# Two layers of attention on one core: q's first rows loaded mid-pipeline, a first score that waits for one bank, a root table asked for ahead, and layer 0's v evacuated and transposed sooner

## What was changed

In layer 0, the evacuation of v's first three projected chunks goes ahead of the normalising of the second image. SyncE issues two of the four `k_b` copies of each chunk in ScalarE's stead. TensorE's first four transposes of v wait only for 27 convolution steps of 36 (all of q and k's, and v's first half), and VectorE copies each of these four out inside its loop over the split's chunks.

In layer 1, q's rows 0 and 1 are read back after the fifth chunk's stores are issued. The first row's first bank pair waits for every use of the banks but the last, the second pair for the last. ScalarE runs one small root on a constant in the stretch where it waits for the group norm, and `add_normed` of the image's second half is moved behind `first_root(0)` and behind `bias_x(0)`.

```diff
--- before.py
+++ after.py
@@ -322,9 +322,12 @@
                 sp.wait_ge(z_out, 16 * 2 * CT + 16 * CT)
                 sp.wait_ge(help_full, 18)
                 for c in range(4):
-                    sp.wait_ge(lo_done, c + 1)
                     cols = slice(c * NB, (c + 1) * NB)
                     half = slice(c * CH, (c + 1) * CH)
+                    sp.wait_ge(unit_op, 2 * c + 2)
+                    for r in range(2, 4):
+                        sp.dma_start(k_b[r * REST:r * REST + TAIL, 0, cols], hi[HALF + REST:KR, c % 2, :]).then_inc(split_in[c % 2], 16)
+                    sp.wait_ge(lo_done, c + 1)
                     for dst, src in ((k_a[HD:2 * HD], lo[HALF:KR]), (q_a[2 * HD:P], lo[0:REST])):
                         sp.dma_start(dst[:, 0, cols], src[:, c % 2, :]).then_inc(split_in[c % 2], 16)
                     for r in range(4):
@@ -469,7 +472,7 @@
                     for dst, src in ((q_a[0:HD], hi[0:HD]), (q_a[HD:2 * HD], hi[0:HD]), (k_a[0:HD], hi[HALF:KR]),
                                      (k_a[2 * HD:P], hi[HALF:HALF + REST])):
                         act.dma_start(dst[:, 0, cols], src[:, c % 2, :]).then_inc(split_in[c % 2], 16)
-                    for r in range(4):
+                    for r in range(2):
                         act.dma_start(k_b[r * REST:r * REST + TAIL, 0, cols], hi[HALF + REST:KR, c % 2, :]).then_inc(split_in[c % 2], 16)
 
                 def evac_far(c):
@@ -520,6 +523,9 @@
                 square(0)
                 square(1)
                 evac_sums(0)
+                act.wait_ge(w_in[1], 48)
+                for c in range(3):
+                    evac_project(1, c, 9)
                 act.wait_ge(gn1_pow, 3)
                 for t in range(CT):
                     act.activation(shift1[:, t:t + 1], away1[:, t:t + 1], ACT.Copy, scale=gy1[:, t:t + 1]).then_inc(gn1_op, 1)
@@ -527,9 +533,6 @@
                 for t in range(CT):
                     act.activation(xin[:, CT + t, :], xin[:, CT + t, :], ACT.Identity,
                                    bias=shift1[:, t:t + 1], scale=gy1[:, t:t + 1]).then_inc(z1_made, 1)
-                act.wait_ge(w_in[1], 48)
-                for c in range(3):
-                    evac_project(1, c, 9)
                 evac_project(1, 3, CONV_OPS)
                 evac_project(1, 4, CONV_OPS)
                 square(2)
@@ -628,8 +631,10 @@
                                         pad[:, c * ROWS + dy:(c + 1) * ROWS + dy, dx:dx + WW],
                                         start=(tap == 0), stop=(tap == TAPS - 1))
                     ins.then_inc(far_full, 1)
-                pe.wait_ge(conv_op, CONV_OPS * 2)
+                pe.wait_ge(conv_op, CONV_OPS + TAPS)
                 for q in range(8):
+                    if q == FAR - 1:
+                        pe.wait_ge(conv_op, CONV_OPS * 2)
                     if q == FAR:
                         pe.wait_ge(far_out, 8 - FAR)
                     transpose_v(q, uses.next())
@@ -933,13 +938,14 @@
                 conv_half(1, vv, 1, 0, 14, range(6, TAPS))
                 unit(0)
                 conv_half(1, vv, 1, 1, 18, range(1), ROWS)
+                dve.wait_ge(vt_set, 2)
                 for c in range(4):
                     low(c)
                     if c < 3:
                         unit(c + 1)
                     conv_half(1, vv, 1, 1, 18, range(1 + 2 * c, 3 + 2 * c), ROWS)
-                dve.wait_ge(vt_set, 2)
-                for q in range(8):
+                    evac_vt(c, uses.next())
+                for q in range(4, 8):
                     evac_vt(q, uses.next())
 
                 def even(i):
@@ -1071,6 +1077,7 @@
         gst = sb("gst", [CP, 5, CT])
         mhalf = sb("mhalf1", [P, KT])
         eps2 = sb("eps2", [CP, 1])
+        warm = sb("warm", [CP, 1])
         neg = sb("neg", [P, NQ, QB])
         o_vb = vb[0:CP, :].rearrange("p (s t n) -> p s t n", s=NQ, t=CT)
         o_neg = neg[0:CP, :, :].rearrange("p s (t n) -> p s t n", t=CT)
@@ -1223,18 +1230,9 @@
                             sp.dma_start(q_dram[r0 + C:r0 + 2 * P, cols],
                                          qst[CP - MORE:CP, s, part, 1, :]).then_inc(q_out[s], 16)
 
-                    for c in range(NCH):
-                        place_k(c)
-                        if c >= 2:
-                            store_q(c - 2)
-                    store_q(NCH - 2)
-                    store_q(NCH - 1)
-                    for s in range(2):
-                        sp.wait_ge(q_out[s], 4 * 16 * NCH // 2 * (b + 1))
-
-                    def load_q(row, s):
-
-                        sp.wait_ge(s_full, b * USE + PRO + NQ * (row - 1))
+                    def load_q(row, s, first=False):
+                        if not first:
+                            sp.wait_ge(s_full, b * USE + PRO + NQ * (row - 1))
                         sp.dma_start(qs[:, s, :, :], q_dram[:, bass.ds(row * P, P)].rearrange("(t p) n -> p t n", p=P)
                                      ).then_inc(qs_in[s], 16)
 
@@ -1268,10 +1266,18 @@
                                     store(t - 2, s)
                                 load_res(t, s, first and b == 0)
 
+                    for c in range(NCH):
+                        place_k(c)
+                        if c >= 2:
+                            store_q(c - 2)
+                        if c == 4:
+                            sp.wait_ge(q_out[0], 4 * 16 * (NCH // 2 * b + 1))
+                            load_q(0, 0, True)
+                            load_q(1, 1, True)
+                    store_q(NCH - 2)
+                    store_q(NCH - 1)
                     for s in range(2):
-                        sp.wait_ge(k_in[s], 6 * 16 * NCH // 2 * (b + 1))
-                    load_q(0, 0)
-                    load_q(1, 1)
+                        sp.wait_ge(q_out[s], 4 * 16 * NCH // 2 * (b + 1))
                     load_q(2, 0)
                     slot(0, 0, True)
                     slot(1, 1, True)
@@ -1383,17 +1389,21 @@
                         act.activation(xg[:, t, cols], xg[:, t, cols], ACT.Identity, scale=gst[:, 2, t:t + 1],
                                        bias=gst[:, 1, t:t + 1]).then_inc(xg_made, 1)
 
+                    act.wait_ge(stat, (STAT + NCH) * b + NCH + 2)
+                    act.activation(warm[:, :], eps2[:, :], ACT.Abs_reciprocal_sqrt, bias=eps2[:, 0:1], scale=2.0)
                     add_normed(0, 0)
                     add_normed(0, 1)
-                    add_normed(1, 0)
                     square_dev(0)
-                    add_normed(1, 1)
                     for i in range(NCH + 2):
                         if i >= 2:
                             high_v(i - 2)
                         if i < NCH:
                             first_root(i)
+                            if i == 0:
+                                add_normed(1, 0)
                             bias_x(i)
+                            if i == 0:
+                                add_normed(1, 1)
                         if 1 <= i <= NCH:
                             high_q(i - 1)
                         if i + 1 < NCH:
@@ -1613,7 +1623,7 @@
                             pe.wait_ge(qs_in[s], 16 * (RB // 2 * b + j + 1))
                         if h == 0:
                             if first and c < 2:
-                                pe.wait_ge(s_free, b * PRO + 2 + PRO)
+                                pe.wait_ge(s_free, b * PRO + 2 + PRO - 1 + c)
                             else:
                                 pe.wait_ge(s_taken, NQ * (RB * b + row) + c - 1)
                         cols = slice(u * CH, (u + 1) * CH)
```

## The program it belongs to

```python
def _L0(x, w_qkv, b_qkv, w_dw, b_dw, w_proj, b_proj, temperature):   # x: (2, 192, 64, 64)
    qkv = einsum('bchw,oc->bohw', x, w_qkv) + b_qkv
    qkv = depthwise_conv_3x3(qkv, w_dw) + b_dw
    q, k, v = split(qkv)                    # 4 heads of 48 channels, 4096 positions
    q, k = l2norm(q), l2norm(k)
    attn = softmax(einsum('bhdn,bhdm->bhnm', q, k) * temperature)
    out = einsum('bhnm,bhdm->bhdn', attn, v)
    return einsum('bchw,oc->bohw', out, w_proj) + b_proj

def _L1(x, ln_w, ln_b, Wq, Wk, Wv, w1, w2):
    xn = layernorm_over_channels(x) * ln_w + ln_b       # tokens: (2, 4096, 192)
    Q, K, V = xn @ Wq.T, xn @ Wk.T, xn @ Wv.T
    S = einsum('bnd,bmd->bnm', Q, K)
    attn = (e1 * softmax(S) + e2 * square(relu(S))) / (e1 + e2)    # e = exp(w)
    return einsum('bnm,bmd->bnd', attn, V) + x

x = x + _L0(groupnorm(x), ...)
x = x + _L1(groupnorm(x), ...)
```

## The kernel as it stood

| | |
|---|---|
| median of 3 runs | 3410.62 us (3407.66 to 3412.9) |
| profiled execution | 3413.54 us, span 3411.8 us, mean granted clock 0.969 |
| PE busy | 3197.9 us (94%) |
| ACT busy | 2204.5 us (65%) |
| DVE busy | 1903.0 us (56%) |
| POOL busy | 934.1 us (27%) |

### Its profile

One profiled execution on the slowest core, in us unless ns is written; L12 is line 12 of the kernel. 1 busy time (PEld: TensorE's weight loads), 2 busy tenths in 40 slices (PEclk: granted clock), 3 DMA queues, 4 the chain that ended last, 5 costly groups with the idle time before them and its releaser, 6 DMA issues. The chain is left out here.

```text
span 3411.8 us, 47896 instructions
## 1 busy us (share of the span) xinstructions
PE 3197.9 (94%) x16354; PEld 1276.1 (37%) x16354; DVE 1903.0 (56%) x2461; ACT 2204.5 (65%) x2428; POOL 934.1 (27%) x485
## 2 busy tenths in 40 slices
PE   3799999999999999999999778999999787999998
PEld 1222222322223222222222234555555344555555
DVE  6551347431553525375111165888888555888886
ACT  5256556566555665565666524988888256888886
POOL 1002021020020210210200001666666213666665
PEclk7799999999999999999999979999999888999999
DMA  5312113111132021210200042677777824777777
GB/s 151 85 33 61 46 34 72 45 38 50 32 84 54 14 60 43 60 49 26 58 11 10 18 121 81 123 143 144 143 144 143 142 90 100 143 142 142 142 142 134
DMA packets 685382, 286.20 MB, mean 84 GB/s; under 512 B 602416, under 2 KB 644144, under 8 KB 682608
## 3 DMA queue, kind: packets, MB, share of 16 engines
q1 hardware_dynamic: 680400, 275.65, 38.0%
q10 hardware_dynamic: 4800, 8.26, 1.1%
HBM read 85.99 MB, written 34.21 MB: 35 GB/s over the span
## 5 line engine op out<-in xcount | busy, mean ns | idle before, releaser
L437 ACT ACTIVATE prob<-ps_s,cur 128x1024 f32<-128x1024 f32 x1024 | 1085.4, 1111 | 723.1 <-PE ps_s L652 722.0
L665 PE MATMUL ps_a<-prob,vt 128*64 128x512 f32 x4096 | 993.3, 606 | 0.0
L1623 PE MATMUL ps_s<-kst,qs 128*128 128x512 f16 x2560 | 640.4, 383 | 29.4 <-DMA qs<-q_scratch 18.8
L1319 POOL TENSOR_TENSOR p_lo<-gp,p_hi 128x1024 f16<-128x1024 f32 x256 | 550.6, 2161 | 399.6 <-ACT p_hi L1453 394.5
L1636 PE MATMUL ps_o<-v_hl,at_hi 128*128 128x384 f16 x2048 | 548.6, 329 | 33.6 <-DMA at_lo<-p_lo 33.3
L646 PE MATMUL ps_s<-q_a,k_a 128*128 128x512 f16 x2048 | 534.7, 383 | 4.2 <-issue 2.2
L1636 PE MATMUL ps_o<-v_hl,at_lo 128*128 128x192 f16 x2048 | 505.5, 248 | 0.0
L665 PEld LDWEIGHTS ps_a<-prob,vt 128*64 128x64 f32 x4096 | 248.7, 136 | 409.7 <-issue 409.0
L1890 DVE TENSOR_SCALAR_CACHE_REDUCE neg<-ps_s,mix 128x1024 f32<-128x1024 f32 x256 | 327.3, 1278 | 132.5 <-PE ps_s L1623 131.3
L1623 PEld LDWEIGHTS ps_s<-kst,qs 128*128 128x128 f16 x2560 | 245.1, 99 | 257.1 <-issue 31.4
L646 PEld LDWEIGHTS ps_s<-q_a,k_a 128*128 128x128 f16 x2048 | 132.5, 97 | 543.4 <-ACT prob L437 471.4
(11 more groups left out here) (226 smaller groups left out, 2728.9 us busy)
## 6 DMA issues: line engine op xcount, KB each, us to landing
z<-z_scratch SPq DMA_DIRECT2D x80, 384.0 KB, 3.8
sq<-rn_scratch SPq DMA_DIRECT2D x14, 768.0 KB, 10.8
qs<-q_scratch SPq DMA_DIRECT2D x64, 128.0 KB, 2.8
rden<-den_scratch SPq DMA_DIRECT2D x64, 96.0 KB, 2.2
o_scratch<-o_s SPq DMA_DIRECT2D x64, 96.0 KB, 1.9
res_scratch<-xg SPq DMA_DIRECT2D x4, 1536.0 KB, 7.3
q_scratch<-qst SPq DMA_DIRECT2D x32, 192.0 KB, 2.4
res<-res_scratch SPq DMA_DIRECT2D x64, 96.0 KB, 2.2
```

Of the source, the lines that this page charges most:

```text
L437: act.activation(prob[:, a % PR, :], ps_s[:, a % 2, :], ACT.Exp, bias=cur[:, slot:slot + 1], scale=1.0 / SPLIT).then_inc(exped, 1)
L665: ins = pe.matmul(ps_a[h * HALF:(h + 1) * HALF, j % 2, :], vt[:, slot, m, :], prob[:, a % PR, h * CH:(h + 1) * CH], start=(m == 0), stop=( ...
L1319: pool.tensor_tensor(p_lo[:, cols], prob[s][:, cols], p_hi[:, cols], ALU.subtract).then_inc(lo_made[c], 1)
L1623: ins = pe.matmul(ps_s[:, c % 2, h * CH:(h + 1) * CH], qs[:, s, qt, :], kst[:, ktile, cols], start=(t == 0), stop=(t == len(terms) - 1))
```

## A guess before measuring

The prediction took three serial openings, where TensorE waits for a chain of other engines, to set the time saved: 3410.6 - 12.0 + 3.2 - 2.8 - 3.2 = 3395.8; it predicted 3395.5 us, range 3388 to 3403.

## Measured

Change in run time: -0.46%.

The changed kernel took 3395.46 us in the median of 6 runs (3390.69 to 3399.81); the kernel before took 3411.10 us in 6 runs (3407.66 to 3413.41). The ratio is 0.9954, with a 95% interval of 0.9942 to 0.9966: 15.6 us less, 0.46%. The forecast was 3395.5 us.

What follows compares the result with a forecast made beforehand.

Steps and rivals of the forecast that it cites:

- the hand-over: Layer 1, q's store and read-back to the first score: it can start near 2114.4, 6.0 us less per image, 12 us for both.
- The clock's share: Layer 1's first score: a shorter idle of TensorE may keep its clock up, up to 2 us per image.
- The root's table: Layer 1's first root: it waited 0.53 us for TensorE, so the table's load was hidden and fetching it ahead brings nothing.
- The moved normalising of the residual: Layer 1, 2.08 us now ahead of the second square, with 0.47 us to spare: about 1.6 us more per image, 3.2 in all.
- V's evacuation ahead of the normalising: Layer 0: with three evacuations ahead, the normalising ends near 83 and v's convolution starts 2.8 us sooner.
- The rest of layer 0: Layer 0's transposes of v: four of eight pieces left after the last tap, half of 7.06 us falls away, 3.2 us net.
- VectorE's block: Layer 0's split loop: VectorE blocks for some us until TensorE's convolutions end, eating what ScalarE's lighter issuing gives.

## Looking back

### Why the prediction was right in its number, and wrong in two of its steps

**The main cause.** The kernel became 15.6 us faster mainly because, in layer 1's two images, the first score no longer waits for q's way out to DRAM and back. With this part of the change alone the kernel took 3398.81 us against 3412.37, 13.6 us less. TensorE's first score used to begin 7.55 and 7.35 us after VectorE began the last low part of q (the second half of q's split into 16-bit parts, its last step before the store); now it begins 1.42 and 1.43 us after it. The forecast for this step was 6.0 us per image; the starts moved by 6.13 and 5.92 us. It worked out as a serial chain does: the read-back was issued at 2117.80 us, behind the stores of all eight chunks, and is now issued at 2074.34 us (image 0), as the first row of queries needs the first chunk alone. The loop behind the hand-over started sooner by what was saved and kept it.

**The clock's share, named but left out of the forecast's sum.** The first bank pair's ten matmuls, from the start to VectorE's first maximum, went from 4.43 to 3.67 us in image 0 and from 4.20 to 2.35 us in image 1. TensorE's idle time ahead of them had been 9.78 and 9.03 us and is now 1.90 and 0.39 us. Busy times by window, from the last low part of q to the first maximum, before (the window, its length, busy time of PE, PEld, DVE, ACT and POOL, granted clock, DMA share, GB/s):

```profile
2112.94:2124.92 11.98, 4.43 (x11) 1.62 (x12) 2.18 (x2) 0.60 (x1) 0.00 (x0) 0.57 0.29 81
2833.83:2845.38 11.55, 4.20 (x11) 1.55 (x12) 2.18 (x3) 0.59 (x1) 0.00 (x0) 0.56 0.30 83
```

and after:

```profile
2109.30:2114.39 5.09, 3.67 (x11) 1.48 (x12) 2.18 (x3) 0.59 (x1) 0.00 (x0) 0.72 0.52 153
2823.46:2827.24 3.78, 3.40 (x18) 1.84 (x17) 2.18 (x2) 0.81 (x1) 0.00 (x0) 1.00 0.52 153
```

A granted clock near 0.5 is the lower of the two levels, 1.2 GHz, and 1.00 is 2.4 GHz. Over the ten matmuls alone the granted clock was 0.52 and 0.55 before, 0.62 and 1.00 after. So the hand-over as a whole gave 6.9 and 7.8 us by the traces, 12.05 us of earlier starts and 2.6 us of clock. The Trainium skill, "TensorE: Matmul & The Clock Gate", section "HAM oscillation — how this bites in real kernels", describes a wait between two bursts of matmuls that makes the second burst start throttled. The trace agrees for the waits of 9.78 and 9.03 us. After 1.90 us the burst began at the upper level (a matmul every 0.21 us) and fell to the lower behind its fourth matmul (one every 0.43 us); after 0.39 us it kept the upper level.

**Which of its two waits mattered.** With the old wait for both bank pairs put back, and the early read kept, the score began 2.55 us after the low part of q instead of 1.4: by the trace the read is about 5 of the 6 us of each image and the bank's wait 1.1. That kernel's median of 3401.99 us is 6.5 us above the changed kernel's where the traces differ by 3.7 us over both images, and that difference was not explained.

**The root's table: right.** The forecast was that fetching ScalarE's table for the root ahead brings nothing, because the first root had waited for TensorE anyway. After the change the root's idle time ahead of it is 3.82 us instead of 0.53, and it begins 16.54 us after the group norm's first copy instead of 16.55.

**The moved normalising of the residual: the mechanism right, the size near but not settled.** The forecast was that it delays the second chunk's square by 1.6 us per image, 3.2 us in all. The square did come 1.4 and 1.3 us later, and from the group norm's first copy to the last low part of q the two prologues together took 2.5 us more than before (219.0 us against 216.6). With the normalising put back, that last part came 0.7 and 0.5 us sooner and the kernel took 3393.39 us, 2.1 us less than the changed kernel, a difference within the noise. So 1.2 of the 2.5 us went with the move in this pair of traces, and no run isolates the rest: two kernels with the same program for layer 1's prologues differed there by 0.7 us.

**V's evacuation ahead of the normalising: wrong.** The forecast was that "the convolution starts 2.8 us sooner". It started 21.94 us after ScalarE's first square of q and k instead of 21.70. With the old order put back in the changed kernel it started 21.1 us after the square, and the kernel took 3392.92 us, 2.5 us less than the changed kernel and within the noise. Over all traces the new order started the convolution 0.2 to 1.2 us later. With the old order put back the first score came 73.9 us after the square instead of 76.2, but more than half of this difference lies between the convolution's start and VectorE's first product of the split of q and k. That stretch took 22.2 us there, 23.5 us in the changed kernel and 23.9 us in the two other traces with the old order, so it does not go with the order. The step that failed is the price of the three evacuations (ScalarE's copies of the projections out of PSUM). The forecast had the normalising end near 83 us, which leaves them some 4.7 us ahead of it; they held it back by 8.15 us, as it began 13.3 us after the square instead of 5.1. They are paced by TensorE: ScalarE waited 3.12, 1.93 and 1.03 us ahead of them, while the granted clock up to them was 0.50, 0.67 and 1.00. TensorE then had nothing to do for 8.37 us. The kernel before had the same waits in another place. Its evacuations behind the normalising:

```profile
78.19 1.24 ACT L447 ACTIVATE pad<-ps_h,vec 112x512 f32<-112x512 f32 x2
...
82.71 0.69 ACT L447 ACTIVATE pad<-ps_h,vec 112x512 f32<-112x512 f32 x1 [3.27 <-PE ps_h L565]
84.93 0.69 ACT L447 ACTIVATE pad<-ps_h,vec 112x512 f32<-112x512 f32 x1 [1.53 <-PE ps_h L565]
86.65 0.69 ACT L447 ACTIVATE pad<-ps_h,vec 112x512 f32<-112x512 f32 x1 [1.03 <-PE ps_h L565]
```

In either order two of the five evacuations find their projection made during the normalising, and three wait for theirs: 5.83 us in all before, 6.08 us after. So the new order moved the waits and took none away.

**The rest of layer 0: the size right by luck, its reason wrong.** The forecast was 3.2 us, from transposing half of v sooner, while VectorE's block would eat what ScalarE's lighter issuing gives. From the first product of the split of q and k into 16-bit parts to the first score, the changed kernel took 30.7 us instead of 33.9: 3.2 us. But with all transposes put back behind the convolution that stretch took 30.2 us, the kernel 3395.02 us as against 3395.46, and the first score came 75.8 us after the square instead of 76.2: the interleaving gave nothing. What gave is that ScalarE issues two `k_b` copies per chunk and not four (1.25 us instead of 2.54). It set the loop's pace: without the interleaving its high parts followed each other 1.3 us faster in each of three steps than in the kernel before, 3.8 us in all. No run puts these copies back by themselves. VectorE did block, for 6.07 us at the first piece, and the half of the transposes that was saved turned into a wait of 2.63 us for the last copies of the split. The Trainium skill, "DMA: Bandwidth & Descriptors", section "Issuing engines are not separate DMA queues", says that issuing transfers from several engines saves only the time of issuing; here that time was the loop's, and the trace agrees.

**Why the number still came out.** Predicted were 12.0 for the hand-over + 2.8 for v's evacuation + 3.2 for the rest of layer 0 - 3.2 for the residual = 14.8 us. The traces show 14.7 us for the hand-over, 3.4 us for all of layer 0 up to its first score and 2.5 us lost in layer 1's prologues. The 2.8 us that were promised for v's evacuation and did not come were made up by 2.6 us of clock in the first scores, which the sum had left out, and by a smaller loss in the prologues. These misses went opposite ways by luck, so the number's closeness says less than the run with the hand-over alone does.

### What to carry to other kernels

Where a pipeline hands over to a loop through DRAM, ask which piece the loop's first step needs, and read it back as soon as that piece has landed: the last store's landing is only the last row's business. Before moving work ahead of a long instruction, look at whether the work waits for another engine: here three of five evacuations waited for TensorE in either place, so the order bought nothing. When one engine's issuing of transfers sets the pace of a split loop, hand some issues to an engine that is idle there, and measure a second change to the same loop by itself, as it may only move the last wait.

### What the runs showed of the hardware that was not expected

- The clock's dividend of a shorter wait was not fixed. After the same idle time of TensorE, the first bank pair's ten matmuls ran at the upper level throughout, or fell to the lower one behind the third or fourth matmul. With the hand-over alone they took 3.96 us to the first maximum in image 0 (granted clock 0.57) and 2.36 us in image 1 (1.00), after 1.92 us of idle time each; with the residual's normalising put back they took 2.35 us in image 0 (1.00) after 1.92 us, and in the changed kernel 3.67 us (0.62) after 1.90 us. What decides it is left open.
- The load of the root's table stands long before the activation that it serves: in image 0 it is at 1956.96 us, at once behind layer 1's first exponential (1956.74 us), and the root on a constant at 1999.75 us took 0.29 us without one of its own; in image 1 it is at 2682.23 us, and that root at 2714.38 us.

```profile
1956.96 1.28 ACT L1393 ACT_TABLE_LOAD   x1
...
1999.75 0.29 ACT L1393 ACTIVATE warm<-eps 96x1 f32<-96x1 f32 x1 [41.51 <-DVE gst L1808]
```
